# Two attention tiles prepared in the stage before, second-half rows kept in SBUF, three banks for the last projections, and the maxima products issued earlier

## The edit

Four things. In the tail of half 1, rows of tiles 0 and 1 of the attention are loaded into buffers that are no longer used, normalised, split and stored, so that the attention begins with reading the strips back (k's strips issued by ScalarE's queue, q's by SyncE's), and the strips of tile 1 are issued right behind. Rows 1024 to 2047 stay in acc, neither stored nor read back. The last projections use b_out, b_gate, b_turn and b_out, in both halves. And in the attention, the maxima product of an even j above 0 is issued behind scores j-1, ahead of the visit.

```diff
@@ state_space
+        def out_bank(s, tail):
+            return {3: b_gate, 4: b_turn}.get(s, b_out) if tail else b_out
@@ sync, behind the walk (nx is 2 in half 1, 0 in half 0)
+                if nx:
+                    sp.wait_ge(lo_ok, NSTR * G)
+                for i in range(nx):
+                    sp.dma_start(q_rows[i], sh.d_x1[i * P:(i + 1) * P, :]).then_inc(q_ld[i], 16)
...
+                for to, ok, hi, lo in ((sh.d_k, klo_ok, k_hi, k_rows), (sh.d_q, qlo_ok, q_hi, q_rows)):
+                    for i in range(nx):
+                        sp.wait_ge(ok, i + 1)
+                        for part, tile in enumerate((hi[i], lo[i])):
+                            sp.dma_start(to[part][i * P:(i + 1) * P, :], tile).then_inc(part_st, 16)
+                sp.wait_ge(part_st, 64 * nx)
@@ tensor, project
-                    after(pe, acc_ok, NT * u + i)
+                    after(pe, acc_ok, NT * u + i - (min(s - 2, 2) if tail and s > 2 else 0))
...
-                            mm = pe.matmul(b_out[:, :], a[:, q, j, t], b[:, j, :],
+                            mm = pe.matmul(out_bank(s, tail)[:, :], a[:, q, j, t], b[:, j, :],
@@ vector, step
+                    if tail and nx and s == 2:
+                        for i in range(nx):
+                            dve.wait_ge(q_ld[i], 16)
+                            dve.bn_stats(x_stats[:, i, :], q_rows[i]).then_inc(xstat_ok, 1)
...
+                    if tail and nx and s == 3:
+                        dve.wait_ge(xrstd_ok, 1)
+                        for i in range(nx):
+                            dve.tensor_scalar(q_rows[i], q_rows[i], x_mv[:, i, 0:1], x_rstd[:, i:i + 1],
+                                              ALU.subtract, ALU.mult).then_inc(xn_ok, 1)
@@ cross_attention, sync
-                load_rows(0, 0, False)
-                load_rows(0, 1, False)
-                store_parts(0, 0)
-                strips(0, 0)
-                store_parts(0, 1)
+                strips(sp, 0, 0, (0,))
                 load_rows(0, 2)
+                strips(sp, 0, 1)
@@ scalar
-                for s in range(2):
-                    high(1, 0, s)
-                    high(0, 0, s)
+                strips(act, 0, 0, (1,))
@@ tensor, step
                     for j in range(NM):
-                        if not tail:
+                        if not tail and (j == 0 or j % 2):
                             maxima(k, g, s, first, j)
                         at = slot(g, s, first, tail, j)
                         if at:
                             scores(k, s, first, *at)
+                        if not tail and j % 2 and j + 1 < NM:
+                            maxima(k, g, s, first, j + 1)
                         if j % HH in (1, 3):
@@ rows of the second half
-                        sp.dma_start(x1[:, s2 % 2, :], sh.d_x1[bass.ds(of, P), :]).then_inc(x1_ld[s2 % 2], 16)
-                    if first and s == 0:
-                        sp.dma_start(sh.d_x1[HALF:TOK, :].rearrange("(t p) e -> p t e", p=P),
-                                     sh.acc[:, :, :]).then_inc(x1_st, 16)
+                        if NS * g2 + s2 < HT:
+                            sp.dma_start(x1[:, s2 % 2, :], sh.d_x1[bass.ds(of, P), :]).then_inc(x1_ld[s2 % 2], 16)
```

More of the change, by code:

```diff
@@ L639, in state_space @@
         entered = sem("act_step_entered")
+        nx = 2 if half else 0
+        x_stats, x_mv = sb("x_stats", [P, 2, 6], F32), sb("x_mv", [P, 2, 2], F32)
+        x_vare, x_rstd = sb("x_vare", [P, 2], F32), sb("x_rstd", [P, 2], F32)
+        q_rows, q_hi = [raw[:, i, :] for i in range(2)], [raw[:, 2 + i, :] for i in range(2)]
+        k_rows, k_hi = [csl[:, i, :] for i in range(2)], [csl[:, 2 + i, :] for i in range(2)]
+        q_ld, k_ld = [sem(f"q_rows_loaded{i}") for i in range(2)], [sem(f"k_rows_loaded{i}") for i in range(2)]
+        xstat_ok, xvare_ok, xrstd_ok = sem("q_stats_done"), sem("q_variance_ready"), sem("q_rstd_ready")
+        xn_ok, qhi_ok, qlo_ok = sem("q_normalised"), sem("q_hi_ready"), sem("q_lo_ready")
+        khi_ok, klo_ok, part_st = sem("k_hi_ready"), sem("k_lo_ready"), sem("parts_stored")
         woutv = sh.d_woutT.rearrange("p e -> (p e)")
@@ L729, in _ @@
                 walk(sp, step, NS, G, 0, swap=SWAP)
+                if nx:
+                    sp.wait_ge(lo_ok, NSTR * G)
+                for i in range(nx):
+                    sp.dma_start(q_rows[i], sh.d_x1[i * P:(i + 1) * P, :]).then_inc(q_ld[i], 16)
+                if nx:
+                    sp.wait_ge(fall_ok, NFALL * NS * G)
+                for i in range(nx):
+                    sp.dma_start(k_rows[i], sh.d_ctx[i * P:(i + 1) * P, :]).then_inc(k_ld[i], 16)
+                for to, ok, hi, lo in ((sh.d_k, klo_ok, k_hi, k_rows), (sh.d_q, qlo_ok, q_hi, q_rows)):
[4 more added lines that the diff above has]
+                sp.wait_ge(part_st, 64 * nx)
             @block.tensor
@@ L740, in statistics, with project @@
                     mm.then_inc(var_ok, 1)
-                def project(g, u, s, i):
+                def project(g, u, s, i, tail=False):
                     q = 0 if s in (7, 0, 1) else 1
@@ L748, in project @@
                             pe.wait_ge(lo_ok, nth("o", 3, g) + 1)
-                    after(pe, acc_ok, NT * u + i)
+                    after(pe, acc_ok, NT * u + i - (min(s - 2, 2) if tail and s > 2 else 0))
+                    if tail and s == 3:
+                        pe.wait_ge(sg_ok, NS * G)
+                    if tail and s == 4:
+                        pe.wait_ge(xt_ok, NS * G)
                     t = slice(i * P, (i + 1) * P)
@@ L779, in step @@
                     for u, i in tiles(EARLY, g, s, first):
-                        project(g, u, s, i)
+                        project(g, u, s, i, tail)
                     if prev1:
@@ L891, in _ @@
                 walk(act, step, NS, G, 3)
+                for i in range(nx):
+                    act.wait_ge(k_ld[i], 16)
+                    act.activation(k_hi[i].bitcast(F32R), k_rows[i], ACT.Copy).then_inc(khi_ok, 1)
+                for i in range(nx):
+                    act.wait_ge(xn_ok, i + 1)
+                    act.activation(q_hi[i].bitcast(F32R), q_rows[i], ACT.Copy).then_inc(qhi_ok, 1)
             @block.gpsimd
@@ L935, in _, with add @@
                 walk(pool, step, NS, G, 3)
+                for i in range(nx):
+                    pool.wait_ge(khi_ok, i + 1)
+                    pool.tensor_tensor(k_rows[i].bitcast(F32R), k_rows[i], k_hi[i], ALU.subtract).then_inc(klo_ok, 1)
+                if nx:
+                    pool.wait_ge(xvare_ok, 1)
+                    pool.tensor_tensor(x_rstd[:, :], x_vare[:, :], sh.neghalf[:, 0:nx], ALU.pow).then_inc(xrstd_ok, 1)
+                for i in range(nx):
+                    pool.wait_ge(qhi_ok, i + 1)
+                    pool.tensor_tensor(q_rows[i].bitcast(F32R), q_rows[i], q_hi[i], ALU.subtract).then_inc(qlo_ok, 1)
             @block.vector
             def _(dve):
-                def add(s, u, i):
+                def add(s, u, i, tail=False):
                     q = 0 if s in (7, 0, 1) else 1
@@ L945, in add @@
                     a = sh.acc[:, q * NT + i, :]
-                    dve.scalar_tensor_tensor(out=a, in0=b_out[:, :], scalar=rstd[:, i:i + 1], in1=a,
+                    dve.scalar_tensor_tensor(out=a, in0=out_bank(s, tail)[:, :], scalar=rstd[:, i:i + 1], in1=a,
                                              op0=ALU.mult, op1=ALU.add).then_inc(acc_ok, 1)
@@ L977, in step @@
                     for u, i in tiles(EARLY, g, s, first):
-                        add(s, u, i)
+                        add(s, u, i, tail)
                     if prev1:
@@ L1009, in step @@
                     for u, i in tiles(TILES, g, s, first):
-                        add(s, u, i)
+                        add(s, u, i, tail)
+                    if tail and nx and s == 2:
+                        for i in range(nx):
+                            dve.wait_ge(q_ld[i], 16)
+                            dve.bn_stats(x_stats[:, i, :], q_rows[i]).then_inc(xstat_ok, 1)
+                        for i in range(nx):
+                            dve.wait_ge(xstat_ok, i + 1)
+                            dve.bn_aggr(x_mv[:, i, :], x_stats[:, i, :]).then_inc(xstat_ok, 1)
+                        dve.wait_ge(xstat_ok, 2 * nx)
+                        dve.tensor_scalar(x_vare[:, :], x_mv[:, :, 1], LN_EPS, None, ALU.add).then_inc(xvare_ok, 1)
+                    if tail and nx and s == 3:
+                        dve.wait_ge(xrstd_ok, 1)
+                        for i in range(nx):
+                            dve.tensor_scalar(q_rows[i], q_rows[i], x_mv[:, i, 0:1], x_rstd[:, i:i + 1],
+                                              ALU.subtract, ALU.mult).then_inc(xn_ok, 1)
                     if first or swap:
@@ L1115, in cross_attention @@
         x1_ld = [sem("x1_loaded0"), sem("x1_loaded1")]
-        x1_st = sem("x1_stored")
```

(74 more changed lines are left out.)

## The program it belongs to

```python
x = x + _L0_attn_ref(_layernorm(x), in_proj_w, conv_w, conv_b, dt_bias, A_log, D, norm_w, out_proj_w)
x = x + _L0_xattn_ref(_layernorm(x), ctx_2048, ctx_2048)
x = x + _L0_ffn_ref(_layernorm(x), gate_up_proj, down_proj)

def _L0_xattn_ref(q, k, v):          # 8 heads cut from the rows: 32 rows x 512 columns each
    qh = q.reshape(b * h, d // h, m)
    kh = k.reshape(b * h, d // h, -1)
    vh = v.reshape(b * h, c // h, -1)
    qk = jnp.einsum('bdm,bdn->bmn', qh, kh) / jnp.sqrt(d // h)
    ret = jnp.einsum('bmn,bcn->bcm', jax.nn.softmax(qk, axis=-1), vh)
    return ret.reshape(b, c, m)
```

## Where the time went without the edit

| what | us |
|---|---|
| three runs | 2236.59, 2245.91, 2244.91 (median 2244.91) |
| the profiled execution | 2243.37 |
| span of its profile | 2240.3 |
| TensorE busy | 2043.8 (91%) |
| VectorE busy | 1480.1 (66%) |
| ScalarE busy | 1262.5 (56%) |
| GpSimd busy | 883.0 (39%) |

### Its profile

The page is one execution under the profiler, slowest core; times in us unless marked ns, Lnnn a source line. Parts: engine busy times, 40 slices in busy tenths (PEclk is TensorE's granted clock), DMA queues, the critical chain, the costliest instruction groups (busy, mean ns, idle before and its releaser), DMA issues. The chain is left out here.

```text
span 2240.3 us, 32184 instructions
## 1 busy us (share of the span) xinstructions
PE 2043.8 (91%) x9864; PEld 1550.9 (69%) x9864; DVE 1480.1 (66%) x2207; ACT 1262.5 (56%) x2501; POOL 883.0 (39%) x695
## 2 busy tenths in 40 slices
PE   6977999999999996995999999999996799996798
PEld 4866788888888884784888888888884333331677
DVE  5875776776777674783877776776763777661653
ACT  3545665665665661553765665665662477774432
POOL 1333543543543532232535535535533123321532
PEclk9998999999999997997999999999998699998899
DMA  3214221222221203224312213311211978872523
GB/s 117 73 72 149 75 72 42 75 84 81 79 70 47 71 29 105 87 85 145 90 53 56 80 55 95 94 56 52 80 38 52 259 209 240 228 203 83 164 85 103
DMA packets 199419, 220.23 MB, mean 98 GB/s; under 512 B 18848, under 2 KB 125472, under 8 KB 199328
## 3 DMA queue, kind: packets, MB, share of 16 engines
q1 hardware_dynamic: 199328, 219.13, 33.1%
HBM read 176.61 MB, written 42.47 MB: 98 GB/s over the span
## 5 line engine op out<-in xcount | busy, mean ns | idle before, releaser
L958 DVE SCALAR_TENSOR_TENSOR s_cb<-s_b_hs,convp,s_cb 128x510 f32<-128x510 f32 (+2 forms) x384 | 286.7, 747 | 359.0 <-ACT s_cb L852 341.2
L917 POOL TENSOR_TENSOR s_h_lo<-s_hf,s_h_hi 128x512 fp32r<-128x512 f32 x128 | 170.5, 1332 | 401.0 <-ACT s_h_hi L861 400.3
L852 ACT ACTIVATE s_cb<-s_b_hs,convp 128x512 f32<-128x512 f32 x128 | 99.2, 775 | 299.5 <-PE s_b_hs L182 298.8
L902 POOL TENSOR_TENSOR s_w_lo<-s_raw,s_w_hi 128x512 fp32r<-128x512 f32 x128 | 194.4, 1539 | 172.2 <-ACT s_w_hi L819 171.7
L1487 DVE TENSOR_REDUCE x_mx<-x_b_s 128x1 f32<-128x512 f32 x256 | 167.9, 684 | 72.3 <-PE x_b_s L1321 71.8
L838 ACT ACTIVATE s_lm<-s_csl,cs 128x128 f32<-128x128 f32 x512 | 199.9, 390 | 0.0
L1424 ACT ACTIVATE x_pt<-x_b_t 128x512 f32<-128x512 f32 x256 | 148.8, 597 | 76.9 <-PE x_b_t L1334 73.1
L182 PE MATMUL s_b_hs<-x_hi,s_w_hi 128*128 128x512 f32 x512 | 141.5, 399 | 34.5 <-POOL s_w_lo L902 29.0
L754 PE MATMUL s_b_out<-s_o_hi,s_h_hi 128*128 128x512 f32 x512 | 152.3, 419 | 19.0 <-DVE acc L946 19.0
L525 DVE SCALAR_TENSOR_TENSOR b_cb<-b_pin,convp,b_cb 128x510 f32<-128x510 f32 (+2 forms) x192 | 142.8, 745 | 38.4 <-ACT b_cb L465 28.7
L1321 PE MATMUL x_b_s<-x_stack_k,x_stack_q 96*128 96x512 f32 x256 | 123.8, 492 | 33.7 <-DMA x_stack_q<-query_lo 19.7
(11 more groups left out here) (174 smaller groups left out, 4700.2 us busy)
## 6 DMA issues: line engine op xcount, KB each, us to landing
s_raw<-in_winT SPq DMA_DIRECT2D x128, 256.0 KB, 4.0
s_csl<-decay_rows SPq DMA_DIRECT2D x128, 256.0 KB, 3.7
s_raw<-in_woutT SPq DMA_DIRECT2D x64, 256.0 KB, 4.0
cbt_rows<-b_cbt SPq DMA_DIRECT2D x16, 768.0 KB, 3.5
s_cbt<-cbt_rows SPq DMA_DIRECT2D x32, 384.0 KB, 6.3
b_raw<-in_winT SPq DMA_DIRECT2D x32, 256.0 KB, 4.2
x_stack_k<-key_hi SPq DMA_DIRECT2D x32, 256.0 KB, 4.2
x_stack_q<-query_hi SPq DMA_DIRECT2D x32, 256.0 KB, 5.8
```

What stands on the lines that cost most here:

```text
L902: pool.tensor_tensor(w, src, hi.bitcast(F32), ALU.subtract).then_inc(lo_ok, 1)
L917: pool.tensor_tensor(h_lo[:, s2 // HPG, s2 % HPG, :], hf[:, s2 % 2, :], h_hi[:, s2 // HPG, s2 % HPG, :].bitcast(F32), ALU.subtract).then_i ...
L958: dve.scalar_tensor_tensor(out=o, in0=two(b_hs[s % 2][:, :])[:, :, 0:S - d], scalar=sh.convp[:, bass.ds(j, 1), CTAPS - 1 - d], in1=o, op0= ...
```

## Expected

The prediction took TensorE to set the end nearly everywhere, so its idle time counts in full. Its terms, 11 + 2.5 + 1.5 - 5, gave 10 us gained and 2235 us, range 2227 to 2243 us.

## On the chip

New time over old: 0.9947, so faster.

The changed kernel takes 2231.01 us (median of 4 runs, 2228.49 to 2233.45) against 2244.28 us for the kernel before (median of 4). The ratio is 0.9947, with a 95% interval of 0.9922 to 0.9973: between 6 and 17.5 us faster. The span of the profiled execution fell from 2240.3 to 2226.3 us. TensorE's busy time hardly moved (2043.8 to 2041.5 us), so what went was idle time.

The account below looks back on a forecast made before the run.

Parts of the forecast that it names:

- The head: Start of the attention: tiles prepared earlier bring the first product 6.5 to 7 us after the strips' issue, 11 us gone.
- The tails: Ends of both state-space halves: three 0.84 us waits on one bank go; 2.5 us gained in half 0, 1.5 in half 1.
- The order: Attention step boundaries: TensorE waits 0.3 us or more for VectorE in some 14 steps; 5 us lost.
- Rows in SBUF: Later attention steps: keeping rows removes transfers, but no product there waits for one; nothing counted.
- The rival: Attention boundaries: reciprocal's wait at maxima 13 adds 0.8 us at each of 14, 11 us more, time 2246 us; no separate chance.

## Looking back

### Why the prediction was nearly right, and which terms were not

**The main cause.** The gain is idle time of TensorE taken out at the head of the attention and in the tails of the state space's two halves, less what the new issue order of the attention's products puts back. In the profiles, with two tiles prepared in the stage before, the first product came 10.28 us after the first transfer of the attention instead of 17.88 us (7.6 us gained). Three banks took 3.43 us from half 0's tail and 3.50 us from half 1's, of which 1.9 us went back into waiting for the stores of the prepared parts. The 16 steps of the attention, with the new order and the second half's rows kept in SBUF, took 5.3 us longer. That makes 7.3 us; the kernel measured 2231.01 us against 2244.28 us, a ratio of 0.9947 with an interval of 0.9922 to 0.9973, which begins at 6 us. The preparation alone, with one bank, the old order and rows in DRAM, measured 2229.96 us against 2240.20 us for the kernel before beside it. The changed kernel with only the order put back measured 2224.96 us against the same 2240.20 us, which is a lower ratio (0.9930) than the change as a whole, though the two intervals overlap; the trace shows the cost of the order directly (5.5 us from the first product to the end of the last step's maxima).

**The head: direction right, size wrong.** The prediction gave this piece 11 us, and it is 7.6. The step that failed is the time from the issue of the first tile's strips (six transfers of 256 KB that bring its k and q back from DRAM) to the first product, put at 6.5 to 7 us; it measured 10.28 us. It was read from the last strip's issue in the kernel before, 6.1 us ahead of the first product. But by then the earlier strips were already moving. The timeline of the kernel before has the first strip 9.03 us ahead of the first product at 1740.80:

```profile
1731.77 0.43 SPq L1189 DMA_DIRECT2D x_stack_k<-key_hi  x1
```

With every other transfer of the head held back until these strips had landed, the time was still 9.30 us, with the 16 engines 90% busy or more at some 210 GB/s. So it is mostly the strips' own 1.57 MB, not company, that takes the time. The Trainium skill, in DMA: Bandwidth & Descriptors, section Bandwidth, gives 341 GB/s for a transfer of 1 MB from HBM to SBUF over 128 partitions, issued by GpSimd. By that figure the strips would move in an estimated 4.6 us. These strips write 32 partitions each and are issued by ScalarE and SyncE, and the trace has 200 to 220 GB/s for them, which is what counts here. The Trainium skill, in DMA: Bandwidth & Descriptors, section "Issuing engines are not separate DMA queues", says that transfers issued by different engines run on the same 16 DMA engines and interleave. The trace agrees: with the other transfers held back, ScalarE's queue (k's strips) and SyncE's (q's) took 31.7% and 31.5% of the engines in the same 12 us, and issuing them side by side did not shorten the 9 us.

**The tails: right, one size low.** The prediction counted 0.84 us for each of three waits on the one bank, 2.5 us in half 0, and 1.5 us in half 1, where the chain of stores would limit it. VectorE adds each projection to the accumulator; before, its last two adds of half 1 read:

```profile
1717.28 0.75 DVE L946 SCALAR_TENSOR_TENSOR acc<-s_b_out,s_rstd,acc 128x512 f32<-128x512 f32 x1 [3.15 <-PE s_b_out L754]
1721.18 0.75 DVE L946 SCALAR_TENSOR_TENSOR acc<-s_b_out,s_rstd,acc 128x512 f32<-128x512 f32 x1 [3.15 <-PE s_b_out L754]
```

With three banks the adds came every 2.72 us instead of 3.9, which is 3.43 us in half 0: the 0.84 us was TensorE's modelled idle time, while the idle time of VectorE ahead of each add (3.15 us before, 1.97 us after) shows 1.2 us per projection. With one bank put back (in the kernel with the preparation alone) the tails took 11.69 and 11.62 us again, as in the kernel before (11.59 and 11.70). Half 1 gained 3.50 - 1.91, or 1.6 us, as forecast, and for the reason forecast.

**The order: right in its mechanism, with one instruction left out.** Maxima 0 to 15 are the products of a step that VectorE reduces; from the reduced values it then forms the parts, five small instructions. The prediction said that the new order takes a visit to the values (eight products, 1.0 us) out of the way from maxima 15 to maxima 2 of the next step, that VectorE needs 2.9 us there (reduction, parts, reduction), and that 5 us would be lost. The trace after has 2.91 us between the two. With only the old order put back, the eleven later steps fell from 18.03 to 17.63 us each, and the attention from the first product to the 16th parts by 5.5 us. What the prediction left out is the setting of ones behind the parts in the first four steps: it makes the same chain 2.2 us longer, and TensorE's wait at the next three boundaries 2.53 us, where it had been 1.66 to 1.69 us in the kernel before. With the ones set ahead of the first product, these waits were gone (from the first parts to the fifth it took 69.25 us instead of 80.14). That the loss came out near 5 us is in part luck. The prediction counted some 14 like boundaries. Beside the old order, the profile has eleven steps dearer by 0.4 us and, at like granted clock, three early ones dearer by some 1.0 to 1.1 us, or 7.5 us together; it is 5.5 us only because the old order ran one early step more at the lower clock (1.6 us) and a first step longer by 0.45 us.

**Rows in SBUF: nothing gained, for another reason than given.** The prediction counted nothing for keeping the second half's rows in SBUF, as no product in the later steps waits for a transfer. No product waits for one directly, but VectorE does: in the kernel before, its reciprocal of the row sums waited for the transfer of the sums 7 times, 11.1 us in all, between 1760 and 2028 us, ahead of the reductions that free TensorE's banks. With the old order, keeping rows in SBUF ended these waits and was worth 2.1 us over the eleven later steps (196.03 to 193.96 us; the two kernels differ in the banks of the tails too, which lie ahead of these steps). With the new order the waits end without it: with the rows back in DRAM the reciprocal waited 0.5 us in all and the steps stayed at 18.02 us. In the five steps whose waits were longest in the kernel before, counted from the parts of the step, the sums landed after 15.2 to 16.0 us there, and after 16.2 to 17.2 us with the old order and the rows in DRAM; the reciprocal is reached after 15.8 us with the new order and after 15.4 us with the old one where it need not wait. So the slower boundary gives the sums 0.4 us, and they land about 1 us sooner; why they do was not tried.

**The rival.** The strongest way to no gain was that the reciprocal would stretch every boundary between two steps by a further 0.8 us. It did not: in the changed kernel the reciprocal waited 0.2 us in all up to the 16th parts.

**The sum.** 10 us was forecast, 2235 us. By its terms, the profiles give 7.3 us: 3.4 us too much was counted at the head, 0.9 too little in half 0's tail, and the steps cost 5.3 for 5. The rest of the measured 13 us isn't explained by a step of the change: 6.7 us of the profiles' difference lie in stretches whose code is the same or nearly so, which differ by 1.5 to 3.5 us each from run to run. With only the second half's rows put back in DRAM, the changed kernel gained 7.1 us (2233.13 us, 10 runs, against 2240.20 us, 19 runs of the kernel before beside it). So that the measured 2231 us lies within 4 us of the forecast is in part luck. The forecast gave 0.46 to a gain of over 0.5% and 0.50 to a time within 0.5%; the measured gain of 0.53%, with an interval of 0.27% to 0.78%, does not tell the two apart.

### What to carry to other kernels

When TensorE is given a product earlier, count the whole chain that frees the product's bank, not the one instruction that reads it: here the last reduction of one step, five small instructions, in some steps a fill of 1.76 us, and the first reduction of the next step all stood between two products. Price a load by the time from the first piece's issue to the last piece's landing; the time from the last issue hides what was already on its way. A part of a change that shortens idle time can be worth nothing once another part has changed what is waited for (rows in SBUF: 2.1 us with the old order, nothing in the same steps with the new), so take them apart one by one.

### What the runs showed that was not expected

After a wait of about 1.7 to 2.5 us at the boundary of two early steps of the attention, TensorE ran part of some steps at the lower clock. In the changed kernel with only the old issue order put back, the steps at 1758.9 to 1779.8 and 1799.1 to 1820.0 have a mean granted clock of 0.92 and take 20.9 us, and the one between, at 1.00, takes 19.3, though TensorE did the same work in all three. In the first of them TensorE stood idle for 1.70 us until 1763.04; in slices of 1 us the granted clock reads 1.00 up to 1763, 0.64, then 0.50 (1.2 GHz, the lower of its two levels) from 1764 to 1766, 0.65, and 1.00 again from 1767. The windows of that kernel:

```profile
1758.90:1779.80 20.90, 19.20 (x104) 7.24 (x100) 14.49 (x27) 13.48 (x24) 3.08 (x3) 0.92 0.57 159
1779.80:1799.10 19.30, 17.55 (x104) 6.78 (x100) 14.47 (x27) 13.39 (x24) 3.09 (x3) 1.00 0.70 190
1799.10:1820.00 20.90, 19.20 (x104) 7.16 (x100) 14.51 (x27) 13.45 (x25) 5.61 (x5) 0.92 0.71 190
```

(The columns are the stretch, its length, the busy time and count of TensorE, its weight loads, VectorE, ScalarE and GpSimd, the granted clock, the DMA share and GB/s.) A wait there can thus cost another 1.6 us, not each time: in the kernel before, three waits of 1.66 to 1.69 us at these boundaries left the clock at 1.00. This is a part of why setting VectorE's ones ahead of the first product gained 10.9 us in the first four steps, where 7 had been counted (four fills of 1.76 us): the changed kernel's step at 0.92 (1754.6 to 1776.5, 21.9 us against 20.4 for its like at 1.00) went with the waits, which is 1.5 us, and the 0.48 us for which VectorE stood idle ahead of each fill went too, 1.9 us in all. What decides whether the clock falls was not tried.
